# Narrow products of an expert layer, put side by side in column groups of TensorE

## What was changed

The gate and up columns of an expert are laid out in DRAM as g 0-127, u 0-127, g 128-255, u 128-255, then g 256-319 and u 256-319 together as one chunk of 128, and last g 320-351 and u 320-351 together, 64 columns. This last half chunk is done as two products of 64 weight columns, each on half of the tokens, that write partitions 0 to 63 and 64 to 127 of one bank. ScalarE and VectorE then do the third hidden chunk in pieces: one silu of 64 rows and two of 32 rows, one product of 64 rows and two of 32 rows. For the shared expert the gate's bank is given free by VectorE after that. The logits of a block of 512 tokens are four products of 128 tokens with 32 weight columns (16 of them zero) that write partitions 32i to 32i + 31; four full transposes take the place of sixteen of 16 rows.

```diff
@@ -235,7 +235,9 @@
     for j in range(KT):
 
         pe.wait_ge(ring.empty(("x2T", n, j)), ring.at[("x2T", n, j)] // len(ring.banks) + 1)
-        mm = pe.matmul(k.ps[0:NE, n, :], k.gate_w[:, j, :], k.x2nt[n][:, j, :], start=(j == 0), stop=(j == KT - 1))
+        for i in range(BT):
+            mm = pe.matmul(k.ps[i * SUB:(i + 1) * SUB, n, 0:P], k.gate_w[:, j, :], k.x2nt[n][:, j, i * P:(i + 1) * P],
+                           start=(j == 0), stop=(j == KT - 1), skip_group_check=True)
     return mm
 
 
@@ -665,6 +667,28 @@
 W_UP = KT * 2 * FI
 W_ALL = W_UP + FM * D
 FROWS = [P, P, FI - 2 * P]
+HALF = P // 2
+TAIL = FI - 2 * P - HALF
+G2, U2 = slice(0, HALF), slice(HALF, P)
+
+
+def tail_rows(a):
+
+    return slice(a * HALF, a * HALF + TAIL), slice(a * HALF + TAIL, (a + 1) * HALF)
+
+
+def up_product(pe, out, tail_out, w, x, m, h, n):
+
+    lo = (2 * m + h) * P
+    for j in range(KT):
+        if (m, h) != (FM - 1, 1):
+            mm = pe.matmul(out, w[:, j, lo:lo + P], x[:, j, :], start=(j == 0), stop=(j == KT - 1))
+        else:
+            for a in range(2):
+                mm = pe.matmul(tail_out[a * HALF:(a + 1) * HALF, :], w[:, j, lo:lo + HALF],
+                               x[:, j, a * n // 2:(a + 1) * n // 2], start=(j == 0), stop=(j == KT - 1),
+                               skip_group_check=True)
+    return mm
 
 
 def weights(a):
@@ -713,11 +737,8 @@
     up, _ = weights(k.w_shared)
     for h, what in enumerate("gu"):
         inner.free(pe, (what, n, m))
-        for j in range(KT):
-            lo = h * FI + m * P
-            mm = pe.matmul(k.ps[0:FROWS[m], inner.bank((what, n, m)), :], up[:, j, lo:lo + FROWS[m]],
-                           k.x2nt[n][:, j, :], start=(j == 0), stop=(j == KT - 1))
-        mm.then_inc(inner.filled, 1)
+        b = k.ps[:, inner.bank((what, n, m)), :]
+        up_product(pe, b, b[:, 0:BW // 2], up, k.x2nt[n], m, h, BW).then_inc(inner.filled, 1)
 
 
 def shared_down(k, pe, outer, n, i, h_out, q):
@@ -737,22 +758,43 @@
     if q >= 2:
         act.wait_ge(s["h_out"], q - 1)
     inner.full(act, ("g", n, m))
-    r = FROWS[m]
-    act.activation(k.silu_shared[q % 2][0:r, :], k.ps[0:r, inner.bank(("g", n, m)), :],
-                   ACT.Silu).then_inc(s["silu_out"], 1)
-    act.wait_ge(s["silu_out"], q + 1)
-    act.sem_inc(inner.empty(("g", n, m)), 1)
+    g, silu = k.ps[:, inner.bank(("g", n, m)), :], k.silu_shared[q % 2]
+    if m < FM - 1:
+        act.activation(silu, g, ACT.Silu).then_inc(s["silu_out"], 1)
+        act.wait_ge(s["silu_out"], q + 1)
+        act.sem_inc(inner.empty(("g", n, m)), 1)
+        return
+    act.activation(silu[U2, :], g[G2, :], ACT.Silu)
+    inner.full(act, ("u", n, m))
+    b = k.ps[:, inner.bank(("u", n, m)), :]
+    tails = silu, k.h_shared[n % 2][:, m, :]
+    for a in range(2):
+        gate, up = tail_rows(a)
+        ins = act.activation(tails[a][up, 0:BW // 2], b[gate, 0:BW // 2], ACT.Silu)
+    ins.then_inc(s["silu_out"], 1)
 
 
 def shared_hidden(k, dve, inner, n, m, s, q):
 
-    r = FROWS[m]
+    h, silu = k.h_shared[n % 2][:, m, :], k.silu_shared[q % 2]
     inner.full(dve, ("u", n, m))
     dve.wait_ge(s["silu_out"], q + 1)
-    dve.tensor_tensor(k.h_shared[n % 2][0:r, m, :], k.ps[0:r, inner.bank(("u", n, m)), :],
-                      k.silu_shared[q % 2][0:r, :], ALU.mult).then_inc(s["h_out"], 1)
+    b = k.ps[:, inner.bank(("u", n, m)), :]
+    if m < FM - 1:
+        dve.tensor_tensor(h, b, silu, ALU.mult).then_inc(s["h_out"], 1)
+        dve.wait_ge(s["h_out"], q + 1)
+        dve.sem_inc(inner.empty(("u", n, m)), 1)
+        return
+    dve.tensor_tensor(h[0:HALF, :], k.ps[U2, inner.bank(("g", n, m)), :], silu[U2, :], ALU.mult)
+    tails = silu, h
+    for a in range(2):
+        _, up = tail_rows(a)
+        half = slice(a * BW // 2, (a + 1) * BW // 2)
+        ins = dve.tensor_tensor(h[HALF:HALF + TAIL, half], b[up, 0:BW // 2], tails[a][up, 0:BW // 2], ALU.mult)
+    ins.then_inc(s["h_out"], 1)
     dve.wait_ge(s["h_out"], q + 1)
-    dve.sem_inc(inner.empty(("u", n, m)), 1)
+    for what in "gu":
+        dve.sem_inc(inner.empty((what, n, m)), 1)
 
 
 def shared_add(k, dve, outer, n, i):
@@ -805,11 +847,9 @@
             turn_rows(k, pe, inner, NB - 1)
             logits(k, pe, inner, NB - 1).then_inc(s["logits_full"], 1)
             inner.free(pe, ("logitsT",))
-            for t in range(NT):
-                if t % BT == 0:
-                    pe.wait_ge(s["logits_out"], t // BT + 1)
-                mm = pe.transpose(ps[:, inner.bank(("logitsT",)), t * NE:(t + 1) * NE],
-                                  logit_rows[0:NE, t * P:(t + 1) * P], c(k, "ident")[0:NE, 0:NE])
+            for n in range(NB):
+                pe.wait_ge(s["logits_out"], n + 1)
+                mm = pe.transpose(ps[:, inner.bank(("logitsT",)), n * P:(n + 1) * P], logit_rows[:, n, :], c(k, "ident"))
             mm.then_inc(inner.filled, 1)
             pe.wait_ge(k.s_shared, 16)
             for n in range(NB - 1):
@@ -835,8 +875,7 @@
             for n in range(NB):
                 if n == NB - 1:
                     act.wait_ge(s["logits_full"], 1)
-                act.activation(logit_rows[0:NE, n * BW:(n + 1) * BW], ps[0:NE, n, :],
-                               ACT.Copy).then_inc(s["logits_out"], 1)
+                act.activation(logit_rows[:, n, :], ps[:, n, 0:P], ACT.Copy).then_inc(s["logits_out"], 1)
             act.wait_ge(s["abs_in"], 1)
             act_done(act, act.activation(ab, x, ACT.Abs))
             act.activation(ex, ab, ACT.Exp, scale=-1.0).then_inc(s["exp_out"], 1)
@@ -909,7 +948,8 @@
                 dve.sem_inc(s["rows_out"], 1)
 
             inner.full(dve, ("logitsT",))
-            dve.tensor_copy(x, ps[:, inner.bank(("logitsT",)), 0:E_]).then_inc(s["abs_in"], 1)
+            turned = ps[:, inner.bank(("logitsT",)), :].rearrange("p (t e) -> p t e", e=SUB)
+            dve.tensor_copy(te(x), turned[:, :, 0:NE]).then_inc(s["abs_in"], 1)
             dve.wait_ge(s["abs_in"], 1)
             dve.sem_inc(inner.empty(("logitsT",)), 1)
 
@@ -1025,12 +1065,9 @@
                 for m in range(FM):
                     if e >= 2:
                         pe.wait_ge(s["h_out"], FM * (e - 2) + m + 1)
+                    b = ps[:, up_bank[p][m], :]
                     for h in range(2):
-                        for j in range(KT):
-                            lo = h * FI + m * P
-                            mm = pe.matmul(ps[0:FROWS[m], up_bank[p][m], h * CAP:(h + 1) * CAP],
-                                           w[:, j, lo:lo + FROWS[m]], k.xet[p][:, j, :],
-                                           start=(j == 0), stop=(j == KT - 1))
+                        mm = up_product(pe, b[:, h * CAP:(h + 1) * CAP], b[:, CAP:CAP + CAP // 2], w, k.xet[p], m, h, CAP)
                     mm.then_inc(s["gu_full"], 1)
 
             def down(e):
@@ -1068,9 +1105,15 @@
                     act.wait_ge(s["gu_full"], FM * e + m + 1)
                     if e >= 2:
                         act.wait_ge(s["h_out"], FM * (e - 2) + m + 1)
-                    r = FROWS[m]
-                    act.activation(k.silu_e[p][0:r, m, :], ps[0:r, up_bank[p][m], 0:CAP],
-                                   ACT.Silu).then_inc(s["silu_out"], 1)
+                    b = ps[:, up_bank[p][m], :]
+                    if m < FM - 1:
+                        act.activation(k.silu_e[p][:, m, :], b[:, 0:CAP], ACT.Silu).then_inc(s["silu_out"], 1)
+                act.activation(k.silu_e[p][U2, FM - 1, :], b[G2, 0:CAP], ACT.Silu)
+                tail, tails = b[:, CAP:CAP + CAP // 2], (k.silu_e[p][:, FM - 1, :], k.he[p][:, FM - 1, :])
+                for a in range(2):
+                    gate, up = tail_rows(a)
+                    ins = act.activation(tails[a][up, 0:CAP // 2], tail[gate, :], ACT.Silu)
+                ins.then_inc(s["silu_out"], 1)
 
             def store(e):
                 p = e % 2
@@ -1106,12 +1149,20 @@
             for e in range(NE):
                 p = e % 2
                 for m in range(FM):
-                    r = FROWS[m]
                     dve.wait_ge(s["silu_out"], FM * e + m + 1)
                     if e >= 2:
                         dve.wait_ge(s["down_full"], ST * (e - 1))
-                    dve.tensor_tensor(k.he[p][0:r, m, :], ps[0:r, up_bank[p][m], CAP:2 * CAP], k.silu_e[p][0:r, m, :],
-                                      ALU.mult).then_inc(s["h_out"], 1)
+                    b = ps[:, up_bank[p][m], :]
+                    if m < FM - 1:
+                        dve.tensor_tensor(k.he[p][:, m, :], b[:, CAP:2 * CAP], k.silu_e[p][:, m, :],
+                                          ALU.mult).then_inc(s["h_out"], 1)
+                dve.tensor_tensor(k.he[p][0:HALF, FM - 1, :], b[U2, 0:CAP], k.silu_e[p][U2, FM - 1, :], ALU.mult)
+                tail, tails = b[:, CAP:CAP + CAP // 2], (k.silu_e[p][:, FM - 1, :], k.he[p][:, FM - 1, :])
+                for a in range(2):
```

(16 more changed lines are left out.)

## What the kernel has to compute

```python
logits = xt @ gate_w.T                                  # 2048 x 16
scores = sqrt(softplus(logits))
_, idx = top_k(scores + gate_b, 2)
w = take_along_axis(scores, idx, axis=1); w = w / sum(w, axis=1)
# each expert gets up to CAP = 256 rows, in order of the tokens
buf = zeros((16, 256, 512)).at[e, posc].add(x_pairs)
g = einsum("ecd,eid->eci", buf, W1)                     # i = 352
u = einsum("ecd,eid->eci", buf, W3)
out = einsum("eci,edi->ecd", silu(g) * u, W2)
y = (out[e, posc] * (w * valid)).sum over the two slots
shared = (silu(xt @ Ws1.T) * (xt @ Ws3.T)) @ Ws2.T      # hidden width 352 as well
return y + shared
```

## The kernel as it stood

| | |
|---|---|
| median of 3 runs | 1193.08 us (1186.43 to 1194.52) |
| profiled execution | 1190.39 us, span 1188.6 us |
| TensorE busy | 1067.3 us (90%) |
| VectorE busy | 475.2 us (40%) |
| ScalarE busy | 278.6 us (23%) |
| 350 to 608 us (experts) | TensorE busy 257.87 of 258.00 us, granted clock 0.99 |
| 247.1 to 350 us (routing, shared expert) | TensorE busy 94.98 of 102.90 us, granted clock 0.97 |
| DMA share, experts | 0.62, 191 GB/s |

### Profiler output for the unedited kernel

How to read it: one execution, slowest core, us unless ns; L and a number is a source line. 1 busy time by engine, 2 the same in 40 slices (tenths; PEclk the granted TensorE clock), 3 DMA queues, 4 the chain that set the end, 5 groups by cost and what they waited for, 6 DMA issues and landing times. The chain is left out here.

```text
span 1188.6 us, 10274 instructions
## 1 busy us (share of the span) xinstructions
PE 1067.3 (90%) x3644; PEld 620.6 (52%) x3644; DVE 475.2 (40%) x956; ACT 278.6 (23%) x555; POOL 229.3 (19%) x254
## 2 busy tenths in 40 slices
PE   4889897999979999999998999997987439898998
PEld 2435443544437766667744444444333238774775
DVE  4585756535321111111015442302678726763000
ACT  2213131450001111111111111114663412343000
POOL 1111111100630000000024556321364410000000
PEclk9898899999989999999999999999897659999999
DMA  9600000030467666667343012000033354332440
GB/s 357 261 0 1 1 1 0 1 151 1 163 239 207 209 204 210 209 215 216 93 161 114 25 46 71 1 1 9 0 139 145 142 205 146 102 103 76 125 158 18
DMA packets 52659, 134.38 MB, mean 113 GB/s; under 512 B 5328, under 2 KB 21712, under 8 KB 49792
## 3 DMA queue, kind: packets, MB, share of 16 engines
q1 hardware_dynamic: 42448, 106.12, 26.9%
q0 software_dynamic: 5664, 18.35, 4.5%
q10 hardware_dynamic: 4496, 9.26, 2.1%
HBM read 95.69 MB, written 38.28 MB: 113 GB/s over the span
## 5 line engine op out<-in xcount | busy, mean ns | idle before, releaser
L1031 PE MATMUL ps<-arena 128*128 128x256 f32 (+1 forms) x768 | 170.7, 383 | 8.0 <-DVE arena L1101 8.0
L1031 PEld LDWEIGHTS ps<-arena 128*128 128x128 f32 (+1 forms) x768 | 140.5, 183 | 41.9 <-issue 15.6
L2026 PE MATMUL ps<-arena,xnt 128*128 128x256 f32 x448 | 102.6, 386 | 4.1 <-DVE arena L2183 2.8
L1113 DVE TENSOR_TENSOR arena<-ps,arena 128x256 f32<-128x256 f32 (+1 forms) x48 | 20.3, 424 | 203.6 <-ACT arena L1072 203.6
L2026 PEld LDWEIGHTS ps<-arena,xnt 128*128 128x128 f32 x448 | 86.3, 194 | 20.3 <-issue 5.8
L1150 POOL DMA_INDIRECT arena<-expert_out,small x32 | 34.3, 1071 | 279.5 <-DMA expert_out<-arena 270.5
L1046 PE MATMUL ps<-arena 128*128 128x512 f32 (+1 forms) x192 | 85.1, 592 | 0.0
L718 PE MATMUL ps<-xnt,arena 128*128 128x512 f32 (+1 forms) x192 | 83.5, 592 | 0.0
L1624 PE MATMUL ps<-arena 128*128 128x512 f32 x128 | 67.7, 676 | 12.3 <-DVE rows L1668 9.8
L718 PEld LDWEIGHTS ps<-xnt,arena 128*128 128x128 f32 (+1 forms) x192 | 34.6, 181 | 46.7 <-issue 46.6
L418 PE MATMUL ps<-arena 128*128 128x512 f32 x128 | 57.3, 596 | 1.3 <-ACT arena L362 1.3
(11 more groups left out here) (303 smaller groups left out, 1454.7 us busy)
## 6 DMA issues: line engine op xcount, KB each, us to landing
xnt<-in_chunks_dram SPq DMA_DIRECT2D x48, 512.0 KB, 3.5
arena<-in_w_expert_dram SPq DMA_DIRECT2D x16, 1408.0 KB, 6.2
arena<-in_w_expert_dram SPq DMA_DIRECT2D x16, 768.0 KB, 5.3
rows_kept<-rows SPq DMA_DIRECT2D x4, 2050.0 KB, 6.9
expert_in<-arena SPq DMA_DIRECT2D x1, 8192.0 KB, 33.5
arena<-expert_in SPq DMA_DIRECT2D x64, 128.0 KB, 6.5
expert_out<-arena ACTq DMA_DIRECT2D x16, 512.0 KB, 6.6
rows<-in_x_dram SPq DMA_DIRECT2D x4, 1024.0 KB, 15.9
```

The source lines that it names most:

```text
L1031: mm = pe.matmul(ps[0:FROWS[m], up_bank[p][m], h * CAP:(h + 1) * CAP], w[:, j, lo:lo + FROWS[m]], k.xet[p][:, j, :], start=(j == 0), stop= ...
L2026: mm = pe.matmul(bank((what, i))[:, hh * SEL:(hh + 1) * SEL], chunk(what, i)[:, j, hh * P:(hh + 1) * P], ht[:, j, :], start=(j == 0), stop ...
```

## Measured

The kernel now needs 1.4% less time.

The changed kernel took 1172.14 us (median of 4 runs, 1169.23 to 1173.57) against 1191.07 us before: ratio 0.9857, 95% interval 0.9829 to 0.9885. A second comparison on another occasion gave 1169.8 us against 1188.5 us, ratio 0.9843 (0.9819 to 0.9866). The change is worth 17 to 19 us.

What follows compares the result with a forecast made beforehand. TensorE was taken to bound the kernel where the change acts. Savings of 9.4 (experts), 4.8 (logits), 0.7 (transposes, copies) and 0.7 (block 0), less 0.9 (last block), sum to 14.7 us: 1178 us, range 1169 to 1188.

Steps and rivals of the forecast that it cites:

- The side: Whole kernel: faster; chances 0.62 for faster by over 1%, 0.31 within 1%, 0.07 slower by over 1%.
- the mechanism: TensorE: narrow products in different column groups overlap; eight 512-column passes took 0.99 us where 3.4 us was expected without overlap.
- The logits: Logits ahead of the routing: 8 passes (3.4 us) per block become 32 (2.2 us); four blocks save 4.8 us.
- the experts: Expert stage: 8 passes (1.71 us) become 16 (1.12 us), saving 0.59 us per expert, 9.4 us over 16.
- the last block: Shared expert's last block: TensorE already waits 3.39 us for VectorE, whose product in pieces adds 0.9 us.
- The strongest rival: Narrow fp32 products: groups don't overlap, experts lose 3.4 us, kernel takes 1202 us; slower by over 1% had chance 0.07.
- the pace of small passes: TensorE: issue limits small overlapping passes to 0.07 us each, from sixteen tiny transposes in 1.16 us.
- logits, transposes and copies: Ahead of the routing: logit passes save 4.8 us; four wide transposes for sixteen and shorter copies save 0.7 us.
- off the path: Shared expert: 1.7 us per block saved on TensorE, which already waits 8.05 us for the scatter; only block 0 counts.
- block 0: Shared expert's first block: of 1.7 us saved on TensorE, a longer tail of about 1 us leaves 0.7 us.

## Review

### Why the prediction was right, and which terms were off

**Forecast and outcome.** 1178 us was forecast, a gain of 14.7 us; 1172.14 us was measured, ratio 0.9857. The side, the range and the mechanism held; the sum's terms did not all hold. The logits gave 4.8 us more than forecast, the experts 1.8 and the last block 0.8 less, and these partly cancelled by luck. Another 2 us of the distance come from the kernel before, which took 1193.08 us when the forecast was made and 1191.07 us in the comparison.

**The main cause: narrow products in different column groups of TensorE run side by side.** The prediction took this from one place in the trace of before, where eight passes of 512 columns in four groups took 0.99 us and not 3.4. It is what made the kernel faster, by 10.3 us in the logits and 7.6 us in the experts. With the same narrow passes in the same number and order, but all in one column group, the kernel took 1191.0 us beside 1189.2 for the kernel before. A 128-column pass then cost 0.112 us (logits) and 0.123 us (experts), against 0.032 and 0.068 us in four and two groups. The strongest rival, that the two passes of an fp32 product keep two groups from overlapping, is refuted by the same numbers. The Trainium skill, "TensorE: Matmul & The Clock Gate", in "Why this matters for your kernels", says that products with few weight columns run at once when their outputs start at different multiples of 32 partitions, and gives 2.38 times for three. This case agrees: four groups made the logits 14.3 / 4.1 = 3.5 times shorter.

**The step that failed: the pace of small passes.** The prediction took 0.07 us as the least distance between passes, from sixteen tiny transposes that took 1.16 us, and so 2.2 us for the logits of a block of tokens. The changed kernel's 96 logit passes of three blocks took 2.83 us, 0.03 us each. Cut from 128 to 32 moving columns they came every 0.013 us, so 0.07 us was no pace of issue. The transposes differ from the logit passes in two ways: each loaded weights of 128 columns (16 rows), in 136 ns from start to end, where a logit pass loads 32 columns in 110 ns; and each wrote all 128 partitions, so that none had a column group of its own. Which of the two held them at 0.07 us was not isolated. The Trainium skill, "TensorE: Matmul & The Clock Gate", in "LDWEIGHTS (loading the stationary operand)", has the load's time go by the columns of the weights and not by their rows. The traces agree: in products a load of 64 columns took 137 ns, one of 96 columns 163 and one of 128 columns 190, and 191 with 96 rows in place of 128; in transposes a load of 128 columns took 141 ns with 128 rows and 136 with 16. The term was mis-sized: logits, transposes and copies were to give 5.5 us (4.8 and 0.7) and gave 10.3 (9.9 in the passes, 0.5 in the transposes). With the logits changed alone the kernel took 1178.6 us beside 1189.2.

**The experts: 9.4 us forecast, 7.6 measured.** The up products of one expert went from 10.37 to 9.75 us, 0.62 saved where 0.59 was expected. (The forecast counted 0.213 us for a pass of 256 columns; 10.37 / 48 is 0.216.) The down products behind them took 5.26 us in place of 5.15, which leaves 0.51 us per expert. That 0.11 us comes only where the down products stand right behind the narrow passes: the last expert's, which stand behind wide ones, took 5.16 us in the changed kernel too (580.60 to 585.76). It does not hang on the overlap, as it was there too with all narrow passes in one column group (575.46 to 580.72, 5.26 us). What it is was not tried. The start also ran longer at the lower clock: the up products of the first two experts took 22.57 us, 3.1 more than twice 9.75, where before they took 23.22, 2.5 more than twice 10.37. Together: 16 x 0.62 - 15 x 0.11 - 0.6 = 7.7 us.

**The shared expert: off the path, as forecast, but dearer at its end.** That TensorE's saved time would only lengthen its wait for the scattered rows held: the wait grew from 8.05 to 9.00 us, and block 0 gave 0.5 us (0.7 forecast). In the last block TensorE waits for VectorE's product of the third hidden chunk, which stands behind the sums of gathered rows in VectorE's order. The forecast put 0.9 us for it, for the product in three pieces, and in pieces it did take 1.57 us in place of 0.67. The stage became 1.7 us longer. The wait went from 3.39 to 5.06 us, since the up products ended 1.5 us sooner, while the pieces ended only 0.3 us later: they took 0.9 us more, but VectorE had the gathered rows 0.7 us sooner. So the wait's end explains 0.3 us of the 1.7. The rest is behind it: the next 20 passes took 11.91 us in place of 10.56, at a granted clock of 0.50 for the first 6 us. That part was not in the forecast. The pieces do not bring it by themselves: with the pieces kept and the narrow passes all in one column group TensorE came to the wait later, waited 3.38 us, went on at the same point of the stage (31.4 us), and the 20 passes took 10.55 us. With the shared expert put back as before and all else changed, the last block took 42.0 us in place of 44.4 and the stage with the routing 0.4 us more. That kernel took 1166.9 us, ratio 0.9814 (0.9786 to 0.9841), where the changed kernel has 0.9857 and 0.9843. So by the stages this part of the change costs about 2 us; the medians point the same way, within overlapping intervals.

**The sum.** 10.3 + 7.6 + 0.5 - 1.7 = 16.7 us over the touched stages, where 5.5 + 9.4 + 0.7 - 0.9 = 14.7 was forecast. The spans of the two profiled runs differ by 17.2 us, the medians by 18.9.

### What to carry to other kernels

A product with 64 or fewer weight columns is worth splitting over its moving columns into column groups when TensorE is what the stage waits for; here the logits, with 16 weight columns, went from 14.1 to 4.1 us of TensorE. Two remainders of 96 weight columns can be laid out as 128 and 64 to make a narrow product; the new layout alone saves no passes, and the gain comes from the two groups (0.123 us a pass in one group, 0.068 in two). Where the stage waits for something else the saved passes come back as a longer wait, and pieces in the silu and product behind them, with the clock that falls during the wait, can make it a loss, here of some 2 us by the stages. A pace read from tiny instructions need not be the pace of other small ones: take it from passes with the same number of weight columns and the same column groups.

### What the runs showed that was not expected

- Fewer passes made a stage longer: with the narrow products of the shared expert the last block took 44.4 us, without them 42.0, and they gained only 0.4 us ahead of the experts.
- Small passes can follow each other far faster than 0.07 us: 88 passes with 32 weight columns and 32 moving columns, in four column groups, in 1.15 us.
- The two fp32 passes of a narrow product do not keep the neighbour group waiting: 16 passes of 128 columns in two groups took 1.02 us (372.30 to 373.32), where all columns one behind the other are 16 x 0.107 = 1.7 us.
- Behind the wait of 5.06 us in the last block the granted clock was 0.50 (1.2 GHz) for about 6 us, and the 20 passes there took 11.91 us; behind 3.39 us (before) they took 10.56, behind 2.63 us (shared expert as before) 10.55. With a wait of 3.17 us, in the kernel with only the logits changed, they took 8.86 us at 1.00, and the clock fell behind them instead: 0.67 in the next 2.6 us, after another wait of 2.32 us. So the length of one wait does not tell what follows it.
